# Two sweeps over an adjacency matrix: the blocks below the diagonal loaded and split once for both products

**Trace summary.** How to read it: one execution, slowest core, us unless ns; L and a number is a source line. 1 busy time by engine, 2 the same in 40 slices (tenths; PEclk the granted TensorE clock), 3 DMA queues, 4 the chain that set the end, 5 groups by cost and what they waited for, 6 DMA issues and landing times.

```text
span 959.7 us, 10522 instructions
## 1 busy us (share of the span) xinstructions
PE 914.0 (95%) x3154; PEld 569.4 (59%) x3154; DVE 720.3 (75%) x697; ACT 484.1 (50%) x569; POOL 230.1 (24%) x273
## 2 busy tenths in 40 slices
PE   5999999999799999999888999999999999999995
PEld 3444444444577777777666677777777544444443
DVE  7999999999978888888499999999999900111122
ACT  2111001111367777776788889888888503222222
POOL 2100000000002000000002313313223167777773
PEclk9999999999999999999999999999999999999997
DMA  9777788777778888885700122323323479999992
GB/s 328 302 263 274 281 322 306 295 265 272 306 294 329 331 327 340 336 327 211 262 0 1 34 62 58 76 46 74 70 50 76 122 244 367 335 346 346 358 336 64
DMA packets 48410, 216.82 MB, mean 226 GB/s; under 512 B 6016, under 2 KB 15104, under 8 KB 25856
## 3 DMA queue, kind: packets, MB, share of 16 engines
q1 hardware_dynamic: 38272, 203.44, 59.5%
q0 software_dynamic: 4736, 10.49, 3.6%
q10 hardware_dynamic: 5376, 2.56, 0.9%
HBM read 212.27 MB, written 4.19 MB: 226 GB/s over the span
## 4 chain that ended last, share of the span: by engine, by line
PE 32%; issue 29%; DVE 19%; DVEq 6%; POOL 6%; ACT 5%; DMA 1%; ACTq 1%; POOLq 0%; SPq 0%
PE psum L502 10%; PE psum L353 7%; DVE top L887 7%; PE psum L437 7%; POOL gathered L1038 5%; DVE idx L889 5%; PE psum L357 5%; DVE a_lo L828 4%; DVEq L892 3%; PE psum L460 3%; DVEq L888 2%; ACT a_hi L563 2%; ACT rows L610 1%; ACT rows L642 1%; ACTq L640 1%
## 5 line engine op out<-in xcount | busy, mean ns | idle before, releaser
L339 PE MATMUL psum<-ring,feat_a 128*128 128x512 f32 x512 | 223.1, 594 | 0.0
L502 PE MATMUL psum<-ring,feat_c 128*128 128x512 f32 x384 | 167.4, 592 | 0.0
L828 DVE TENSOR_TENSOR a_lo<-ring,a_hi 128x2048 fp32r<-128x2048 f32 x64 | 145.9, 2291 | 27.7 <-ACT a_hi L563 27.7
L339 PEld LDWEIGHTS psum<-ring,feat_a 128*128 128x128 f32 x512 | 96.6, 191 | 115.8 <-issue 115.8
L610 ACT ACTIVATE rows<-psum,sq_col 128x1024 f32<-128x1024 f32 x128 | 139.1, 1109 | 33.3 <-PE psum L437 21.7
L563 ACT ACTIVATE a_hi<-ring 128x2048 fp32r<-128x2048 f32 x64 | 123.0, 1923 | 62.4 <-PE psum L357 54.2
L887 DVE MAX8 top<-rows 128x8 f32<-128x4096 f32 x32 | 141.5, 4422 | 8.6 <-ACT rows L642 5.5
L889 DVE FIND_INDEX8 idx<-top,rows 128x8 uint32<-128x4096 f32 x32 | 141.4, 4420 | 0.3 <-issue 0.3
L1038 POOL DMA_INDIRECT gathered<-scaled_features,idx_now x128 | 122.4, 956 | 44.2 <-issue 37.0
L732 DVE TENSOR_TENSOR acc<-acc,ring 128x2048 f32<-128x2048 f32 x56 | 128.7, 2298 | 5.7 <-issue 1.1
L642 ACT ACTIVATE rows<-rows 128x2048 f32<-128x2048 f32 x64 | 122.7, 1917 | 6.2 <-DVE z_norm L853 0.9
(11 more groups left out here) (102 smaller groups left out, 828.3 us busy)
## 6 DMA issues: line engine op xcount, KB each, us to landing
ring<-in_at SPq DMA_DIRECT2D x176, 1024.0 KB, 4.9
early_tiles<-in_at SPq DMA_DIRECT2D x32, 512.0 KB, 5.1
x_sb<-in_x SPq DMA_DIRECT2D x8, 256.0 KB, 8.2
gathered<-scaled_features,idx_now POOLq DMA_INDIRECT x128, 5.3
out<-out_sb ACTq DMA_DIRECT2D x8, 256.0 KB, 6.9
scaled_features<-feat_now POOLq DMA_DIRECT2D x6, 256.0 KB, 2.8
scaled_features<-feat_c POOLq DMA_DIRECT2D x2, 256.0 KB, 4.5
b_row<-in_b ACTq DMA_DIRECT2D x3, 64.0 KB, 11.0
```

The source lines that it names most:

```text
L339: last = nc.tensor.matmul(psum[:, bank, :], feat_a[:, t, :], ring[:, g % SLOTS, k, :], start=(t == 0), stop=(t == TILES - 1))
L502: last = nc.tensor.matmul(psum[:, bank, :], feat_c[:, t, :], ring[:, g % SLOTS, k, :], start=(t == 0), stop=(t == TILES - 1))
L828: nc.vector.tensor_tensor(a_parts[1][:, g % 2], ring[:, g % SLOTS], a_parts[0][:, g % 2].bitcast(F32), ALU.subtract).then_inc(dve_groups, 1)
```

**Old kernel.**

- Time, median of 3: 967.67 us
- The profiled execution's own time: 961.33 us
- Its span in the profile: 959.7 us
- PE busy: 914.0 us, 95%
- DVE busy: 720.3 us, 75%
- ACT busy: 484.1 us, 50%
- POOL busy: 230.1 us, 24%
- DMA: 216.82 MB, mean 226 GB/s

**Reference program.**

```python
h = jnp.maximum(_layernorm(x), 0.0)
# layer 0
A_prime = a * A;  A_prime[i, i] += 1 - a
x = x + relu((A_prime @ h) / A_prime.sum(axis=1)[:, None] @ W.T + b)
h = jnp.maximum(_layernorm(x), 0.0)
# layer 1, with d = 1 / sqrt(row sums of its matrix)
def _lap_mul(A, x): return d[:, None] * (A @ (d[:, None] * x))
z = leaky_relu(_lap_mul(A, h) @ W1 + b1, 0.1)
d2 = maximum(sq[:, None] + sq[None, :] - 2.0 * (z @ z.T), 0.0)
S = exp(-sqrt(d2 + 1e-10) / 2)          # the 4 largest of each row kept, the rest 0
x = x + _lap_mul(S + A, h) @ W2 + b2
```

**Patch.** The matrix of blocks is walked in another order. In the first sweep chunk r starts at its diagonal block and comes to the 28 blocks below the diagonal (source s < r) last; by then the scaled features of those sources exist. Such a block is split at once, and its high and low part serve both products: 24 fp32r matmuls into two PSUM banks, with `feat_a` in two parts as well. The second product's part is kept in `h_t`. The second sweep then reads only the 36 blocks at and above the diagonal, in the order of chunks 0, 7, 1, 6, 2, 5, 3, 4, and its chains of small steps begin at least four blocks apart. The layer norm's subtract, multiply and relu become one activation on ScalarE with a scale and a bias. The hardware loops are written out, the copies `z_hi_now` and `z_lo_now` on GpSimd are gone, and the first two rows of the search are made interleaved with the last two chains.

```diff
+    FIRST = [(r, s) for r in range(CHUNKS) for s in [*range(r, CHUNKS), *range(r)]]
+    SECOND = [(r, s) for r in SECOND_ORDER for s in range(r, CHUNKS)]
+    THIRD = [(c, g) for c in range(EARLY, CHUNKS) for g in range(GROUPS)]
+    BLOCKS = FIRST + SECOND + THIRD
+    SECOND_AT, THIRD_AT = len(FIRST), len(FIRST) + len(SECOND)
+    twice = [n < SECOND_AT and s < r for n, (r, s) in enumerate(BLOCKS)]
+    split = {n: m for m, n in enumerate(n for n in range(THIRD_AT) if n >= SECOND_AT or twice[n])}
+    split_at = {m: n for n, m in split.items()}
+    last_of = [SECOND_AT + max(i for i, (r, s) in enumerate(SECOND) if r == c) for c in SECOND_ORDER]
+    finish_at = [last_of[0] + 1]
+    for k in range(1, CHUNKS):
+        finish_at.append(max(last_of[k] + 1, finish_at[-1] + FINISH_STEP))
...
-        z_hi_now = sb("z_hi_now", [P, K, P], F32R)
-        z_lo_now = sb("z_lo_now", [P, K, P], F32R)
+        fa_now = sb("fa_now", [P, K, P], F32R)
+        nbias0 = sb("nbias0", [P, TILES])
+        nbias = sb("nbias", [P, K])
+        fa_lo_b = sb("fa_lo_b", [P, 3 * K, P], F32R)
...
+            def load(n):
+                if n >= SLOTS:
+                    before = n - SLOTS
+                    if before >= THIRD_AT or (before < SECOND_AT and not twice[before]):
+                        sp.wait_ge(pe_blocks, before + 1)
+                    if before < THIRD_AT:
+                        sp.wait_ge(dve_blocks, before + 1)
+                r, s = BLOCKS[n]
+                sp.dma_start(slot(n).rearrange("p k n -> p (k n)"), at_d[r, s]).then_inc(load_done[n % SLOTS], DMA)
...
+            def plain(n, feat, bank, first, final):
+                s = BLOCKS[n][1]
+                arrived(pe, n)
+                for k in range(K):
+                    last = nc.tensor.matmul(psum[:, bank, :], feat[:, s * K + k, :], slot(n)[:, k, :],
+                                            start=(first and k == 0), stop=(final and k == K - 1))
+                last.then_inc(pe_blocks, 1)
...
+            def in_parts(n, into):
+                s = BLOCKS[n][1]
+                m = split[n]
+                pe.wait_ge(feat_b_ready, s + 2)
+                pe.wait_ge(hi_ready, m + 1)
+                for k in range(K):
+                    for bank, hi, lo, first, final in into:
+                        nc.tensor.matmul(psum[:, bank, :], hi(s, k), a_parts2[0][:, m % 2, k, :],
+                                         start=(first and k == 0), stop=False)
+                        nc.tensor.matmul(psum[:, bank, :], lo(s, k), a_parts2[0][:, m % 2, k, :], start=False, stop=False)
+                if n < SECOND_AT:
+                    pe.wait_ge(lo_ready, m + 1)
+                else:
+                    pe.wait_ge(dve_blocks, n + 1)
+                for k in range(K):
+                    for bank, hi, lo, first, final in into:
+                        last = nc.tensor.matmul(psum[:, bank, :], hi(s, k), a_parts2[1][:, m % 2, k, :],
+                                                start=False, stop=(final and k == K - 1))
+                last.then_inc(pe_blocks, 1)
...
+            for n, (r, s) in enumerate(FIRST):
+                j = n % GROUPS
+                if r == 0:
+                    transposes(s)
+                if twice[n]:
+                    pe.wait_ge(fa_ready, s + 1)
+                    in_parts(n, ((r % 2, fa_hi_at, fa_lo, False, j == GROUPS - 1),
+                                 (BANK_PART + r % 2, fb_hi_at, fb_lo_at, s == 0, s == r - 1)))
+                else:
+                    plain(n, feat_a, r % 2, j == 0, j == GROUPS - 1)
+                if r == 0 and j == GROUPS - 1:
                     for name in ("wt", "w1", "w2"):
                         pe.wait_ge(small_in[name], DMA)
                     pe.wait_ge(consts, 1)
-            pe.wait_ge(small_in["ident"], DMA)
-            run_sweep(stream, first1, lambda c, g: finish1(c - 1) if g == 0 else None)
+                if r > 0 and j == 0:
+                    finish1(r - 1)
+                if r >= 3 and j == 1:
+                    pe.wait_ge(part_kept, r - 2)
...
+            for i, (r, s) in enumerate(SECOND):
+                n = SECOND_AT + i
+                k = SECOND_ORDER.index(r)
+                if s == r and k >= 2:
+                    pe.wait_ge(y_ready, k - 1)
+                in_parts(n, ((k % 2, fb_hi_at, fb_lo_at, s == r, s == CHUNKS - 1),))
+                for c in range(CHUNKS - 1):
+                    if n == finish_at[c] + 1:
+                        weigh2(c)
+                    if n == finish_at[c] + 4:
+                        turn_z(c)
+                    if n == finish_at[c] + 6:
+                        sum_squares(c)
...
+            pe.wait_ge(z_done, CHUNKS - 1)
+            pe.wait_ge(q_done, CHUNKS - 1)
+            turn_z(CHUNKS - 2)
+            pair(0, 0)
+            weigh2(CHUNKS - 1)
+            pair(0, 3)
+            sum_squares(CHUNKS - 2)
+            turn_z(CHUNKS - 1)
+            pe.wait_ge(z_done, CHUNKS)
+            pe.wait_ge(q_done, CHUNKS)
+            pair(0, 1)
+            pair(1, 0)
+            sum_squares(CHUNKS - 1)
+            pair(1, 3)
+            pair(1, 1)
+            pe.wait_ge(z_done, CHUNKS + 1)
+            pe.wait_ge(q_done, CHUNKS + 1)
+            for b in range(EARLY):
+                nc.tensor.matmul(psum[:, b, :], zeros[:, 0:P], zeros[:, :], start=True, stop=False, skip_group_check=True)
+            pair(0, 2)
+            pair(1, 2)
+            for t in range(2, TILES):
+                i, k = divmod(t, K)
+                for q in range(PAIRS):
+                    pair(t, q)
+                if i >= 2:
+                    pe.wait_ge(tile_in[k], (i - 1) * DMA)
+                    pe.wait_ge(feat_c_ready, i - 1)
+                    early(k, feat_c[:, t - 2 * K, :])
...
             def h_of(g):
-                act.wait_ge(h_norm, g + 1)
-                nc.scalar.activation(feat_a[:, g * K:(g + 1) * K, :], h1[:, g * K:(g + 1) * K, :], ACT.Relu).then_inc(h_ready, 1)
+                act.wait_ge(nbias_ready, g + 1)
+                for t in range(g * K, (g + 1) * K):
+                    last = nc.scalar.activation(feat_a[:, t, :], x_sb[:, t, :], ACT.Relu, scale=rstd0[:, t:t + 1], bias=nbias0[:, t:t + 1])
+                last.then_inc(h_ready, 1)
...
             def features(c):
                 act.wait_ge(norm_ready, c + 1)
-                nc.scalar.activation(tiles(h1, c), norm[:, :, :], ACT.Relu)
+                for k in range(K):
+                    t = c * K + k
+                    nc.scalar.activation(h1[:, t, :], x_sb[:, t, :], ACT.Relu, scale=pow_out[:, 0, k:k + 1], bias=nbias[:, k:k + 1])
                 nc.scalar.activation(tiles(d_col, c), pow_out[:, 1, :], ACT.Copy)
+                act.drain()
                 act.wait_ge(feat_b_ready, c + 1)
                 for k in range(K):
-                    nc.scalar.activation(feat_now[:, k, :], norm[:, k, :], ACT.Relu, scale=pow_out[:, 1, k:k + 1])
+                    nc.scalar.activation(feat_now[:, k, :], h1[:, c * K + k, :], ACT.Copy, scale=pow_out[:, 1, k:k + 1])
                 act.drain()
                 nc.scalar.activation(tiles(feat_b[0], c), feat_now[:, :, :], ACT.Copy).then_inc(h1_ready, 1)
-            with act.Fori(0, CHUNKS - 1) as c:
-                features(c)
...
+            def upper(n):
+                m = split[n]
+                if m >= 2:
+                    act.wait_ge(pe_blocks, split_at[m - 2] + 1)
+                arrived(act, n)
+                nc.scalar.activation(a_parts2[0][:, m % 2], slot(n), ACT.Copy).then_inc(hi_ready, 1)
+            def round_fa(s):
+                act.wait_ge(fa_ready, s)
+                nc.scalar.activation(fa_now[:, :, :], tiles(feat_a, s), ACT.Copy).then_inc(fa_rounded, 1)
+            def keep_part(r):
+                act.wait_ge(pe_blocks, (r + 1) * GROUPS)
+                act.wait_ge(y1_ready, r + 1)
+                nc.scalar.activation(cols(h_t, r), psum[:, BANK_PART + r % 2, :], ACT.Copy).then_inc(part_kept, 1)
+            for n, (r, s) in enumerate(FIRST):
+                j = n % GROUPS
+                if twice[n]:
+                    upper(n)
+                if r >= 2 and j == 0:
+                    keep_part(r - 1)
+                if r >= 1 and j == 1:
+                    round_fa(r - 1)
+                if r >= 1 and j == 2:
+                    features(r - 1)
...
+            for n in range(SECOND_AT, THIRD_AT):
+                upper(n)
+                if n == SECOND_AT:
+                    keep_part(CHUNKS - 1)
+                if n == SECOND_AT + 3:
+                    features(CHUNKS - 1)
+                for k in range(CHUNKS):
+                    if n == finish_at[k] + 5:
+                        squares(k)
+                    if n == finish_at[k] + 6:
+                        upper_z(k)
+                    if n == finish_at[k] + 8:
+                        upper_norm(k)
...
+            upper_norm(CHUNKS - 3)
```

(244 more changed lines are left out.)

410 lines of the change are left out of this document (129 added, 281 removed).

**Estimate beforehand.** The prediction took TensorE to bound the first sweep, with VectorE hardly freer, and loads, TensorE and VectorE all near their limit in the second. Terms: -92 + 55 + 12 + 7 + 3 - 5 = -20 us, giving 948 us, range 925 to 972.

**Effect.** Run time went up by 2.8%.

The changed kernel takes 991.84 us (991.35 to 993.39) where the kernel before took 967.01 us in the same rounds: a ratio of 1.0277, 95% interval 1.0258 to 1.0297. It is 25 us slower; the forecast was 948 us, faster. The span of the profiled execution is 990.3 us, against 959.7 us before.

The account below looks back on a forecast made before the run.

Parts of the forecast that it names:

- A shared block costs 1.97 us more than a plain one: First sweep: 28 blocks take 24 fp32r matmuls, 5.46 us, in place of 3.49 us; 55 us added.
- The stalls in the first sweep are 12 us: First sweep, late chunks: VectorE's load and new features on ScalarE holding back the splits add an estimated 12 us.
- VectorE has about as much to do as TensorE in the late chunks: First sweep: 28 subtractions of 2.29 us, 64 us, join VectorE's sums and small steps in the late chunks.
- A removed block of the second sweep saves 3.28 us: Second sweep: 28 blocks go at 3.28 us each, 92 us saved; loads, TensorE and VectorE are near their limit.
- the denser chains take 7 us back: Second sweep: chains every four or five blocks instead of eight cost 0.2 us more for each of 36 blocks.
- The way from the last block to the first search grows by 3 us: Between second sweep and first search: two chains and two rows now lie there, 3 us more.
- Loops written out give 5 us: Whole kernel: less cost between steps without the loops, 5 us off.
- The rival: Engines wait in turn through two split buffers: shared block 6.5 us, second sweep 3.7 us a block, 973 us; slower 0.16.

**Why the forecast of a gain was wrong.**

**The main cause.** The kernel is slower because ScalarE takes its work in program order, and there the new features of a chunk stand ahead of the rounding of the shared blocks. The features wait for a long chain on VectorE; ScalarE idles up to 13.10 us before them, TensorE finds its next block unsplit and waits 4.47, 7.55, 6.06 and 6.03 us in chunks 4 to 7 and 6.20 us in the second sweep, and runs the next matmuls at half rate. With the features moved behind one or two more roundings, and with them only the VectorE step that uses them, the kernel took 955.3 us, a ratio to the kernel before of 0.991 in place of 1.028. With the sharing undone in its place, and the rest of the change kept, the ratio was 1.008. The Trainium skill, page "TensorE: Matmul & The Clock Gate", section "Architectural detail: the array is 16× 32×32, not 1× 128×128", says that ScalarE's and VectorE's queues are strictly first in, first out, while TensorE may only pull weight loads ahead. The traces agree as to ScalarE: the two blocks that it rounds 2.9 and 8.2 us into chunk 5 where the features are late are rounded from 17.1 us on, back to back, behind the features in the kernel as changed.

**Step by step.**

- *A shared block costs 1.97 us more than a plain one, 28 of them 55 us.* Right. In chunk 5 of the changed kernel shared blocks follow each other every 5.44 us, against 3.49 us for a plain one. With the features late, chunks 1 to 7 took 268.3 us against 202.2 us before, 66 us more, which leaves 11 for stalls.
- *The stalls in the first sweep are 12 us.* This is the step that failed. As the change was written, chunks 1 to 7 took 297.4 us, 95 more than before, so the stalls were 40 us: 25.2 us of waits for high parts, 4.0 for low parts, some 7 us for 37 matmuls at half rate behind the four long waits, and a few more. The prediction named the hold by the new features in half a sentence and put one estimate on it together with VectorE's load. Amounts of work can't show it: in chunk 5 VectorE was busy for 37.8 us both where the chunk took 48.1 us and where it took 40.0. The wait could have been read from code and trace: in chunk 5 the features stand behind block 2, the first shared block is block 3, and VectorE's chain needs TensorE's transposes of the row sums, two sums and some 6 us of small steps. In the kernel before, where ScalarE had nothing else to do, the features of chunk 4 began 14.4 us after that chunk was closed at 161.13 us:

```profile
175.52 0.63 ACT L548 ACTIVATE h<-norm 128x512 f32 x1 [26.24 <-DVE norm L786]
```

Three plain blocks, all that chunk 5 has ahead of its shared ones, keep TensorE busy for 3 x 3.49 = 10.5 us.

- *VectorE has about as much to do as TensorE in the late chunks.* True, and nearly harmless. Leaving the row sums of the shared blocks out, 64 us of VectorE's work, moved the time from a ratio of 1.028 to 1.025, with overlapping intervals; with the features late, from 0.991 to 0.986, where chunk 7 alone gave 3.8 of the 4.2 us seen in the trace: a wait of 2.38 us for a low part and 1.6 us for eight matmuls at half rate behind it.
- *A removed block of the second sweep saves 3.28 us, and the denser chains take 7 us back.* -85 us was forecast, -73.7 came. With the features late the stretch from `prod_t` of chunk 7 to the last sum of squares but one fell from 141.9 to 134.0 us, so 8 of the missing 11 us are the same cause. The last 3 us stay open.
- *The way from the last block to the first search grows by 3 us.* It grew by 11.8, the second term that failed. The sharing is not the reason: with the sharing undone it had grown by 11.4. Making row 0 of the search first, and not in turn with row 1, took 1.6 us off it and 2.4 us off a later wait. The other 10 us are put down to two chains of small steps after the last block instead of one, with a granted clock of 0.94 there and not 1.00; that is argued from the order of the trace, and no run took one of the chains away, so the cause stays open.
- *Loops written out give 5 us.* Not shown. From the first search to the end it was 0.6 us, with a wait of 2.39 us in it that the kernel before does not have; the other kernels with the loops written out needed from 3.8 us less to 1.6 us more there than before. At the start, with the sharing undone, the first sweep ended 3.2 us earlier than before; the layer norm's move and the loops both lie in that number, and no run separates them.
- *The rival: a shared block at 6.5 us, 973 us in all.* Its sign was right, but it asked for too little and for the wrong reason. The shared blocks that don't stand behind features run at TensorE's pace: 12 matmuls in 2.7 us, 24 in 5.5.

**What was possible.** Without any stall the first sweep would pay 55 us and the second give back 85 to 92: some 30 us of 967, about 3%. This is an estimate; the kernel with the features late gained 0.9%. The stall of one misplaced step, paid five times with its clock, is as large as that.

**What to carry to other kernels.**

When work is moved into a stage, write down each engine's program order around it and ask for every wait in it what stands behind. A step that waits for another engine's long chain belongs behind all the work that the bottleneck will want meanwhile, as far as the buffers allow; here two places in the order were worth 35 us. The sum of each engine's work bounds the time of such a change from below only.

**What the hardware did that was not expected.**

**A wait costs more than its length.** After the 6.03 us wait of chunk 7 the matmuls of 512 columns started every 0.43 us, which is the 1.2 GHz level, for ten of them, and then every 0.23 us (2.4 GHz). That is 2 us on top of the wait:

```profile
314.91 0.63 PE L361 MATMUL psum<-a_hi,fa_lo_a 128*128 128x512 f32 x1
315.34 0.44 PE L359 MATMUL psum<-a_hi,feat_b_hi 128*128 128x512 f32 x1
315.62 0.39 PE L361 MATMUL psum<-a_hi,feat_b_lo 128*128 128x512 f32 x1
315.85 0.39 PE L359 MATMUL psum<-a_hi,fa_hi 128*128 128x512 f32 x1
```

A shorter wait was followed by it in one execution and not in another. TensorE's timeline of the changed kernel, then of the one with row 0 of the search made first, at the same matmuls, up to which the two kernels do the same:

```profile
356.85 1.20 PE L368 MATMUL psum<-a_lo,feat_b_hi 128*128 128x512 f32 x4 [2.38 <-DVE a_lo L794]
```

```profile
358.53 2.07 PE L368 MATMUL psum<-a_lo,feat_b_hi 128*128 128x512 f32 x4 [2.38 <-DVE a_lo L792]
```

**A tiny GpSimd step takes over twice as long when VectorE is ahead of it.** The power of 8 values per partition takes 1.64 us in chunks 1 to 5 and 3.6 us later, where a subtraction of two SBUF operands had begun just before it. Timeline of GpSimd in the changed kernel, chunks 5 and 7, and VectorE's subtraction:

```profile
198.59 1.64 POOL L1041 TENSOR_TENSOR pow_out<-pow_in,neg_half 128x8 f32<-128x8 f32 x1 [40.24 <-DVE pow_in L843]
...
300.43 2.29 DVE L794 TENSOR_TENSOR a_lo<-ring,a_hi 128x2048 fp32r<-128x2048 f32 x1
300.60 3.61 POOL L1041 TENSOR_TENSOR pow_out<-pow_in,neg_half 128x8 f32<-128x8 f32 x1 [47.84 <-DVE pow_in L843]
```

The copy `fa_hi` shows the same: 0.61 us with VectorE idle, in chunk 5 of the changed kernel, 2.61 us in the kernel with the features late, where a subtraction had begun 0.14 us before. In the changed kernel the next features wait for this power. The Trainium skill, page "SBUF — State Buffer", section "Who interferes with whom", says that "A DVE instruction with two SBUF inputs contends with a GpSimd instruction that reads SBUF", and that issue order decides who blocks. These rows agree: the added time, 2.0 us, is about what was left of the 2.29 us subtraction.
